# A token tower on one core: another order of its preparation, 16 counting matmuls instead of 32, GpSimd weighting the values, and the exponentials put ahead of the norm chains

## What was changed

**Preparation in another order.** The 16-bit ids are converted by ACT instead of DVE, and the zeros of `v_cnt` are written by ACT instead of POOL, and only where nothing else will write. PE makes the first two tiles of `h0` ahead of everything else, ACT copies them apart from the third, and DVE takes their moments and the variance ahead of the one-hot codes; the third tile's moments come after the normalised rows. There is one matmul row for keys and queries: the queries are read out of the key row twice, so L1014 and L1015 go. The query's low part moves behind the first `spread_keys`, and the copy of its high part behind the penalty. Of four `spread_keys` on DVE three stay; the fourth becomes two copies on ACT. The residual's coefficients move from the middle of the scores to the preparation, and with them `u_h0`.

The diff, cut to its core:

```diff
-            step(V.tensor_copy(x_b[:], x_f[:].rearrange("p b j -> p (b j)")))
+            act.wait_ge(xf_ready, 1)
+            nc.scalar.activation(x_b[:], x_f[:].rearrange("p b j -> p (b j)"), ACT.Copy).then_inc(xb_ready, 1)
+            nc.scalar.activation(v_cnt[:, :, :, B * VB:P].rearrange("p s k n -> p (s k) n"),
+                                 ident[:, 0:P - B * VB].unsqueeze(1).to_broadcast([P, STATES * PAIRS, P - B * VB]),
+                                 ACT.Copy, scale=0.0).then_inc(value_zero, 1)
+            for n, (a, z) in enumerate(((0, 2), (2, 3))):
+                act.wait_ge(h0_done, n + 1)
+                nc.scalar.activation(h0[:, a:z], ps[:, BK_H0, a * D:z * D].rearrange("p (t d) -> p t d", d=D),
+                                     ACT.Copy).then_inc(h0_ready, 1)
...
-            G.memset(v_cnt[:], 0.0).then_inc(value_zero, 1)
...
-            low_w1(0)
             pool.wait_ge(var_ready, 2)
             G.tensor_tensor(rstd[:, 0], var[:, 0], neg_half[:], ALU.pow).then_inc(rstd_ready, 1)
-            for e in range(1, E):
+            def weigh_counts():
+                pool.wait_ge(values_copied, 2)
+                pool.wait_ge(row_masks, 2)
...
+            def weigh_values(b):
+                heads_of = [P, PAIRS, 2, HD]
+                for st in range(STATES):
+                    G.tensor_tensor(v_cnt[:, st, :, b * VB:(b + 1) * VB].rearrange("p k (m e) -> p k m e", m=2)[..., 0:HD],
+                                    v_rows[:, st * D:(st + 1) * D].rearrange("p (k m e) -> p k m e", k=PAIRS, m=2),
+                                    count_half[:, b * STATES + st].unsqueeze(1).unsqueeze(3).to_broadcast(heads_of),
+                                    ALU.mult).then_inc(v_ready, 1)
+            weigh_counts()
+            weigh_values(0)
+            weigh_values(1)
+            pool.wait_ge(side_ready, PAIRS - 1)
+            pool.wait_ge(last_side, 2)
+            for e in range(E):
                 low_w1(e)
...
+            for i in range(NT):
+                residual_base(i)
             act.wait_ge(clsrow_done, 1)
             nc.scalar.activation(cls_row[:], ps[0:B * J, BK_CNT, 384:512], ACT.Copy).then_inc(clsrow_ready, 1)
-            act.wait_ge(queryrow_done, 1)
+            act.wait_ge(keyrow_done, 1)
+            nc.scalar.activation(query_side[Q_HI:Q_LO + H].rearrange("p (b q) -> p b q", b=B),
...
+            def spread_keys(h):
+                act.wait_ge(key_split, 2)
+                nc.scalar.activation(key_side[:, :, h], keys_hl[:].bitcast(F32), ACT.Copy,
+                                     scale=head_of_row[:, h:h + 1]).then_inc(last_side, 1)
+            spread_keys(H - 2)
+            spread_keys(H - 1)
...
-            for n in range(5):
+            squares(0)
+            squares(1)
+            act.wait_ge(count_done, 1)
+            nc.scalar.activation(count[:], ps[:, BK_CNT, 256:256 + B * STATES], ACT.Copy).then_inc(values_copied, 1)
+            act.wait_ge(v_done, 1)
+            nc.scalar.activation(v_rows[:], ps[:, BK_QV, 0:STATES * D], ACT.Copy).then_inc(values_copied, 1)
+            for n in range(2, 5):
                 squares(n)
...
+            def take_residual(i):
+                act.wait_ge(att_done, i + 1)
+                nc.scalar.activation(h1[:, i], ps[:, att_bank(i), 3 * P:4 * P], ACT.Copy).then_inc(h1_ready, 1)
...
-            for b in range(B):
-                pe.wait_ge(hot_ready, 2 + b)
-                for k in range(b * J, (b + 1) * J):
-                    mm = M(ps[0:B * STATES, BK_CNT, 192:192 + SYM], hot_code[:, k], hot_sym[:, :, k],
-                           start=(k == 0), stop=(k == B * J - 1))
+            pe.wait_ge(hot_ready, 3)
+            for j in range(J):
+                if j == J // 2:
+                    for i in range(2):
+                        pe.wait_ge(xn_ready, i + 1)
+                        xt = nc.tensor.transpose(ps[:, BK_XNT, i * P:(i + 1) * P], xn[:, i], ident[:])
+                    xt.then_inc(xnt_done, 1)
+                mm = M(ps[0:B * STATES, BK_CNT, 128:128 + B * SYM], hot_code[:, j].rearrange("p b s -> p (b s)"),
+                       hot_sym[:].rearrange("p c (b j) -> p j b c", b=B)[:, j], start=(j == 0), stop=(j == J - 1))
...
-            M(ps[:, BK_QUERY, 0:2 * P], kq, xn_t[:], start=True, stop=True)
-            M(ps[:, BK_QUERY, 2 * P:ROWS], kq, xn_t[:, HALF:HALF + P], start=True, stop=True).then_inc(queryrow_done, 1)
...
-                M(ps[:, BK_CHAIN, 3 * P:4 * P], heads_t[:, i], wm_sb[:], start=True, stop=True).then_inc(att_done, 1)
+                pe.wait_ge(u_ready, i + 1)
+                M(ps[:, att_bank(i), 3 * P:4 * P], heads_t[:, i], wm_sb[:], start=True, stop=False)
+                M(ps[:, att_bank(i), 3 * P:4 * P], ident[:], u_h0[:, i], start=False, stop=True).then_inc(att_done, 1)
```

More of the change, by code:

```diff
@@ L151, in build @@
         query_side = sb("query_side", [P, ROWS], F32R)
+        count = sb("count", [P, B * STATES])
+        v_rows = sb("v_rows", [P, STATES * D])
         count_half = sb("count_half", [P, B * STATES, 2])
@@ L414, in _ @@
             step(G.memset(state_absent[:], 0.0))
+            step(G.memset(own_batch[:], 1.0))
             step(G.memset(before[:], 1.0))
@@ L870, in _ @@
             normalise_heads(0)
-            shift(2, 0)
-            shift(2, 1)
+            for k in range(PAIRS):
+                shift(2, k)
+            dve.wait_ge(small_in, 16 * SMALL)
             residual(0)
-            shift(2, 2)
-            shift(2, 3)
+            normalise_heads(1)
             double_norm(0)
-            normalise_heads(1)
-            dve.wait_ge(small_in, 16 * SMALL)
+            normalise_heads(2)
             residual(1)
@@ L1031, in values, with wait_side @@
                 mm.then_inc(v_done, 1)
+            def wait_side(k):
+                if k < PAIRS - 1:
+                    pe.wait_ge(side_ready, k + 1)
+                else:
+                    pe.wait_ge(last_side, 2)
             def direct(n):
```

253 lines of the change are left out of this document (122 added, 131 removed).

## The computation

```python
h = _L0_tok_ref(weight, x, end_ids)      # weight[x], plus 1.5 * weight[end id] of the next end token behind it
h = h + _L0_attn_ref(_layernorm(h), Wq, Wk, Wv, Wm)
h = h + _L0_ffn_ref(_layernorm(h), ln_g, ln_b, w_r, b_r, W1, b1, W2, b2)

# attention, 8 heads, one number per token and head for query and key:
A = -(Q[:, :, :, None] - K[:, :, None, :]) ** 2
P = jax.nn.softmax(A / d ** 0.5, axis=-1)
O = jnp.einsum('bhts,bhse->bhte', P, V)
return head_result @ Wm + input1
# ffn: 8 experts of 128 -> 512 -> 128, gelu, the two best of 8 by a router's logits, mixed by their softmax
```

## The kernel as it stood

| | |
|---|---|
| median of 3 runs (lowest to highest) | 114.56 us (114.24 to 115.45) |
| the profiled execution's own time | 113.89 us |
| its span, first to last instruction | 112.0 us |
| busy: PE, DVE, ACT, POOL | 89.1, 65.4, 52.3, 30.7 us |
| PE's granted clock, mean | 0.939 |

### One profiled run, no edit

How to read it: one execution, slowest core, us unless ns; L and a number is a source line. 1 busy time by engine, 2 the same in 40 slices (tenths; PEclk the granted TensorE clock), 3 DMA queues, 4 the chain that set the end, 5 groups by cost and what they waited for, 6 DMA issues and landing times.

```text
span 112.0 us, 1463 instructions
## 1 busy us (share of the span) xinstructions
PE 89.1 (80%) x449; PEld 72.7 (65%) x449; DVE 65.4 (58%) x189; ACT 52.3 (47%) x110; POOL 30.7 (27%) x54
## 2 busy tenths in 40 slices
PE   0054984279888892969899999999999999989950
PEld 0033852265568792957597778778778777689950
DVE  1998793888998948078692630340422407476980
ACT  0604931005689960502185455565564557207860
POOL 6890799950000003030300000540505225000000
PEclk9999999999999999587555999999999999999999
DMA  0599995710000000000000000000000000002674
GB/s 7 83 339 394 298 290 145 322 53 3 0 0 6 0 0 0 0 0 0 0 3 0 6 0 0 0 0 0 0 0 12 0 0 0 0 0 86 245 280 138
DMA packets 8168, 7.59 MB, mean 68 GB/s; under 512 B 1441, under 2 KB 6241, under 8 KB 8033
## 3 DMA queue, kind: packets, MB, share of 16 engines
q1 hardware_dynamic: 7440, 7.41, 21.0%
q10 hardware_dynamic: 720, 0.10, 0.5%
HBM read 5.40 MB, written 2.11 MB: 67 GB/s over the span
## 4 chain that ended last, share of the span: by engine, by line
PE 50%; issue 4%; DVE 2%; ACT 1%; POOL 0%
PE ps L1164 19%; PE ps L1249 7%; PE ps L1153 7%; PE ps L1154 6%; PE ps L1155 6%; PE ps L1176 1%; PE ps L1111 1%; ACT hn_t L519 1%; PE ps L1107 1%; POOL rstd L450 0%; PE ps L1232 0%; PE ps L1229 0%; PE ps L1226 0%; DVE tab L967 0%; DVE tab L969 0%
## 5 line engine op out<-in xcount | busy, mean ns | idle before, releaser
L1164 PE MATMUL ps<-w_f 128*128 128x384 f32 x64 | 26.1, 497 | 0.0
L584 ACT ACTIVATE w_f<-ps,ffn_cols 128x384 f32<-128x384 f32 x32 | 18.2, 580 | 16.2 <-PE ps L1155 16.1
L1153 PE MATMUL ps<-hn_hi,w_hi 128*128 128x384 f32 (+2 forms) x35 | 21.5, 614 | 0.0
L931 DVE SCALAR_TENSOR_TENSOR term<-ps,ffn_cols,gate_bc 128x384 f32<-128x384 f32 (+2 forms) x9 | 5.1, 571 | 23.0 <-PE ps L1164 16.0
L470 POOL TENSOR_TENSOR acc<-acc,term 128x384 f32<-128x384 f32 x6 | 8.6, 1441 | 32.5 <-DVE term L931 32.5
L1154 PE MATMUL ps<-hn_lo,w_hi 128*128 128x384 f32 (+2 forms) x35 | 12.9, 367 | 0.0
L1155 PE MATMUL ps<-hn_hi,w_lo 128*128 128x384 f32 (+2 forms) x35 | 12.8, 366 | 0.0
L1164 PEld LDWEIGHTS ps<-w_f 128*128 128x128 f32 x64 | 11.9, 194 | 0.9
L1083 PE MATMUL ps<-v_cnt,prob 128*128 128x128 f32 x72 | 10.6, 301 | 0.4 <-ACT prob L511 0.4
L450 POOL TENSOR_TENSOR rstd<-var,neg_half 128x1 f32<-128x1 f32 x6 | 3.2, 542 | 27.0 <-DVE var L818 27.0
L1153 PEld LDWEIGHTS ps<-hn_hi,w_hi 128*128 128x128 f32 x35 | 7.8, 222 | 4.2 <-issue 0.6
(11 more groups left out here) (180 smaller groups left out, 144.9 us busy)
## 6 DMA issues: line engine op xcount, KB each, us to landing
w_f<-in_w SPq DMA_DIRECT2D x4, 512.0 KB, 6.8
w_f<-in_w SPq DMA_DIRECT2D x8, 256.0 KB, 6.9
out_y<-w_f SPq DMA_DIRECT2D x6, 256.0 KB, 2.5
cls_all<-cls_dram SPq DMA_DIRECT2D x1, 1024.0 KB, 4.2
out_y<-w_f SPq DMA_DIRECT2D x4, 128.0 KB, 2.4
wm_sb<-in_wm ACTq DMA_DIRECT2D x1, 64.0 KB, 2.5
emb<-in_weight SPq DMA_DIRECT2D x1, 32.0 KB, 2.8
ffn_cols<-in_ffn_columns ACTq DMA_DIRECT2D x1, 24.0 KB, 5.3
```

The costliest lines, as they stand in the source:

```text
L584: nc.scalar.activation(hid[:, e % 2, f], ps[:, n % 4, 0:ROWS], ACT.Gelu, bias=b1_col[:, e, f:f + 1]).then_inc(gelu_ready, 1)
L1153: M(dst, w1_hi[:, e, c], hn_hi[:, rows], start=True, stop=False)
L1164: M(ps[:, 4 + e % 2, 0:ROWS], w2_f[:, e, f], hid[:, e % 2, f], start=(f == 0), stop=(f == FT - 1)).then_inc(down_done, 1)
```

## On the chip

Run time went down by 7.6%.

The changed kernel takes 106.12 us (median; 105.69 to 106.53), the kernel before 114.72 us in the same session: a ratio of 0.9245, 95% interval 0.9176 to 0.9313. The forecast was 105.7. The profiled execution of the changed kernel took 105.69 us, its span is 104.0. Medians, here and further down, are over all executions of a kernel, the ratios only over those within 1.5% of its fastest.

What follows compares the result with a forecast made beforehand. DVE was taken to pace the preparation and PE the experts, with gains counted at the third tile's split. Profiled: 113.89 - 6.3 - 1.0 - 2.0 + 0.4 = 105.0 us; median forecast 105.7, range 103.4 to 110.0.

Steps and rivals of the forecast that it cites:

- Part A: Preparation up to the first score matmul: 6.3 us gained, before 0.4 given back; first score at 18.05 instead of 24.36.
- Part B: The scores: DVE loses nine weighting instructions and one spread; 1.0 us gained, between 0 and 2.2.
- Part C: The norm chains: 3.1 us less from reordering, 1.1 given back; 2.0 us gained, between 1.2 and 3.1.
- the 0.4: Preparation: delay of the transpositions by eight counting matmuls ahead of them on PE, middle of 0 and 0.8 us.
- carry to variance: Preparation on DVE: seven of 14 instructions stay, so half of 2.64 us, 1.3 us, goes.
- the normalisations: Preparation on DVE: two instructions, 1.55 us beside POOL's low part, would take 0.6 together without it; 1.0 goes.
- the penalty: Preparation on DVE: an instruction on six partitions, 1.35 us beside POOL's low parts, should take 0.3.
- the counting matmuls: Preparation on PE: eight ahead of the transpositions take 0.9 us if doubled columns are free; otherwise transpositions come 0.8 late.
- The upper bound: Preparation: if doubled columns double the counting matmuls' time, the transpositions come 0.8 us late.
- the give-back: Norm chains: three early expert blocks can stand before the third transpose on PE; 1.1 us lost, between 0 and 1.9.
- The rival of the late POOL: Norm chains: nine weighting instructions of about 0.8 us make the first root 2.9 late; 108.6 us, chance 0.16.
- high at once: Experts: PE's clock is high immediately, so 6.4 us at 1.2 GHz shrink by 3.2; 102.5 us, chance 0.05.

## Review

### Why the prediction was right, and where it was not

**The total** was right within 0.5 us, in part by luck: for the profiled execution 105.0 was forecast and 105.69 measured. Part A fell short by 1.2 us and the experts took 0.3 more; part B came out 0.6 better, and the time outside the span fell by 0.2. Behind parts B and C stands PE's clock, which neither sum has: 0.7 to 0.9 us in the scores and 0.9 to 1.1 in the norm chains came with a higher clock and not with less work.

**Part A: 4.7 and not 5.9** (6.3 less the 0.4). Its single steps held: the symbols at 5.78 (forecast 5.95), carry to variance in 1.18 us (1.3), the normalisations 0.61 (0.6), the penalty 0.34 (0.3), from the penalty to the first score 3.76 (3.95), with ACT last, which its own run confirms. That POOL's low parts made the rows of before long is shown from both sides, at the first score 1.83 us by putting them back, 2.55 by taking them away. The step that failed is the counting matmuls: "I take the middle, 0.4, as neither row nor form decides". They cost 1.64 us at the first score. The upper bound was what happened ahead of the transpositions (0.90 of waiting), but the second eight cost DVE another 0.75 at the counts' row, and that wait was in no term: the sum asked what stands ahead of the transpositions and not what stands behind them. The earlier trace rows had a clue that I did not use: 32 matmuls of 64 columns in 3.72 us are 16 of 128 in 3.78; with each column read 64 bytes from the last, before and after, the change saves instructions and no time.

**Part B: 1.6 and not 1.0**, and not for its reasons. The sum counts what DVE loses and does not ask at which clock PE makes the scores. At a clock that rises equally late the change is worth 0.7 us, 0.24 of it the weighting; that is below the forecast, and nearer to PE setting the pace than to DVE. The fourth spread was not tried alone. The remaining 0.7 to 0.9 are the clock's earlier rise.

**Part C: 2.0, as forecast, in part for other reasons.** The two intervals fell by 3.45 (forecast 3.1) and 1.6 were given back (1.1). But 0.9 to 1.1 of it came with the clock, not the order. The step "3.76 us is one chain's passage when nothing is queued ahead; the other interval of 6.87 had exponentials behind" named the queue and gave no price to the low clock that stood in the same stretch: with the old order and a full clock the first two moments lie 5.93 us apart in the one run and 5.68 in the other, with the new order 4.34.

**What the end hangs on.** The prediction worked with the split of the third tile's rows. Moving that by 1.38 moved the time by nothing measurable. For a gain that comes ahead of the blocks this made no difference, since everything moves along; for the give-back it did.

**POOL** had 0.93 us to spare where 0.5 was forecast, its six products took 0.365 each (0.48). Its "beyond it each microsecond goes onto the end" was wrong: a root 1.28 us late cost nothing. The rival of the late POOL, with the root 2.9 late at 108.6, should have stood at 105.7 + 2.9 - 1.28 = 107.3 at most.

**The clock** fell as before, 6.7 us of it behind the split (6.4). The rival "high at once", 102.5, was priced as if PE alone set the pace there; with the clock low for 3.42 us or less the kernel takes 104.33, and PE waits 1.49 us for ACT, which has its table to load.

### What to carry to other kernels

Ask of every elementwise instruction on VectorE that is longer than its size says what GpSimd does on SBUF beside it; to move that work elsewhere was worth 2.5 to 3.2 of 114 us here without any other change. Merging matmuls saved instructions and no time here, because as many columns were read at the same price: see how far apart in memory the columns lie, and count the waits on both sides of the new group. Before a difference between two stages is put down to their instructions, compare the clock in both by rows of equal matmuls; a column that has no record yet does not say it. A stage's last row is a marker for the end only if the engine that bounds the next stage waits for it: move it alone, and see whether the end follows.

### What the runs showed of the hardware that I had not expected

A matmul that reads 128 16-bit columns 64 bytes apart took 0.236 us, one that reads 128 adjacent ones 0.126. Instructions on very few partitions wait for GpSimd as large ones do: on six partitions the penalty took 1.35 us beside the low parts and 0.34 without. ACT's change of its table took 1.28 us, and the first activation of the experts started about 0.1 us behind it. The clock's rise moved between two executions: with PE's starts equal up to 23.39, it came about 2 us later in the one than in the other, and the scores hung on it. And 17 idle matmuls in gaps of 0.55 to 1.17 us were enough to shorten the stretch at 1.2 GHz behind them from 10.24 to 3.42 us or to do away with it.
